# The first pair of an attention and experts block, set up chunk by chunk, with its own places for row maxima and projections

**Profiler page.** The page is one execution under the profiler, slowest core; times in us unless marked ns, Lnnn a source line. Parts: engine busy times, 40 slices in busy tenths (PEclk is TensorE's granted clock), DMA queues, the critical chain, the costliest instruction groups (busy, mean ns, idle before and its releaser), DMA issues.

```text
span 799.0 us, 27816 instructions
## 1 busy us (share of the span) xinstructions
PE 770.7 (96%) x11373; PEld 506.8 (63%) x11373; DVE 599.1 (75%) x1556; ACT 469.0 (59%) x811; POOL 620.8 (78%) x632
## 2 busy tenths in 40 slices
PE   6899999999999999999999999999999999889996
PEld 2255766566656665666566656665666678767674
DVE  4878787878787878687868786878687733787787
ACT  4346666665666666656666666666656683335552
POOL 6778899889989998999899889988999993123443
PEclk9699999999999999999999999999999999989999
DMA  4620404040404040404041304120423300000000
GB/s 145 134 63 2 95 2 104 2 94 2 104 2 94 4 102 3 94 14 92 2 95 28 78 2 94 42 65 8 88 52 74 104 3 2 2 2 2 15 14 28
DMA packets 18797, 39.02 MB, mean 49 GB/s; under 512 B 2720, under 2 KB 10304, under 8 KB 18560
## 3 DMA queue, kind: packets, MB, share of 16 engines
q1 hardware_dynamic: 16624, 35.68, 20.1%
q10 hardware_dynamic: 2064, 1.70, 0.7%
HBM read 5.53 MB, written 1.05 MB: 8 GB/s over the span
## 4 chain that ended last, share of the span: by engine, by line
PE 74%; issue 11%; POOL 8%; DVE 2%; ACT 0%; POOLq 0%; DVEq 0%; ACTq 0%
PE bank L588 14%; PE bank L591 14%; PE bank L542 10%; PE bank L605 10%; PE bank L619 8%; PE bank L609 8%; POOL prob_lo L1330 4%; POOL prob_lo L1310 4%; PE bank L490 2%; PE bank L492 2%; PE bank L491 2%; PE bank L590 2%; PE bank L553 2%; DVE part_max L1006 1%; PE bank L548 0%
## 5 line engine op out<-in xcount | busy, mean ns | idle before, releaser
L1310 POOL TENSOR_TENSOR prob_lo<-prob 128x512 f16<-128x512 f32 (+1 forms) x576 | 556.8, 996 | 69.2 <-ACT prob L839 66.1
L839 ACT ACTIVATE prob<-bank 128x512 f32<-128x512 f32 (+1 forms) x576 | 329.0, 574 | 225.8 <-PE bank L591 214.6
L1006 DVE TENSOR_REDUCE part_max<-bank 128x1 f32<-128x512 f32 x384 | 238.1, 682 | 49.9 <-PE bank L542 48.2
L588 PE MATMUL bank<-ops 128*128 128x512 f16 (+3 forms) x640 | 222.3, 347 | 0.3 <-ACT prob L839 0.3
L591 PE MATMUL bank<-ops 128*128 128x512 f16 (+3 forms) x640 | 219.2, 348 | 0.0
L605 PEld LDWEIGHTS bank<-v_ext,prob 128*128 128x128 bf16 x2176 | 128.0, 98 | 113.3 <-issue 33.7
L605 PE MATMUL bank<-v_ext,prob 128*128 128x65 f16 x2176 | 162.0, 194 | 0.7 <-ACT prob L839 0.7
L619 PE MATMUL bank<-v_ext,prob_lo 128*128 128x65 f16 x2176 | 160.2, 194 | 1.0 <-POOL prob_lo L1310 1.0
L609 PE MATMUL bank<-v_ext,prob 128*128 128x64 f16 x2176 | 160.2, 193 | 0.0
L1003 DVE CUSTOM_DVE_ANT_0 bank<-bank,wide_max 128x128 f32<-128x128 f32 (+3 forms) x256 | 117.9, 522 | 13.7 <-PE bank L542 12.2
L619 PEld LDWEIGHTS bank<-v_ext,prob_lo 128*128 128x128 f16 x2176 | 104.9, 98 | 1.5 <-POOL prob_lo L1310 1.4
(11 more groups left out here) (165 smaller groups left out, 1173.7 us busy)
## 6 DMA issues: line engine op xcount, KB each, us to landing
ops<-pair_qk SPq DMA_DIRECT2D x62, 256.0 KB, 4.4
ops<-pair_qk SPq DMA_DIRECT2D x15, 512.0 KB, 4.6
w2T<-pair_qk SPq DMA_DIRECT2D x8, 256.0 KB, 5.7
w1T<-pair_qk SPq DMA_DIRECT2D x7, 256.0 KB, 6.0
w_cur<-w_all ACTq DMA_DIRECT2D x7, 192.0 KB, 4.9
x_sb<-in_L_attn_x_dram SPq DMA_DIRECT2D x4, 256.0 KB, 4.5
oT<-in_L_attn_w_kv_up_dram SPq DMA_DIRECT2D x1, 1024.0 KB, 8.2
ops<-pair_qk SPq DMA_DIRECT2D x8, 128.0 KB, 2.9
```

Of the source, the lines that this page charges most:

```text
L588: nc.tensor.matmul(part, ops[h][:, KA, keys], ops[h][:, QA, qs], start=True, stop=False)
L839: nc.scalar.activation(prob[:, n % RING, 0:width], score_bank[n % 2][:, 0:width], ACT.Exp).then_inc(exps, 1)
L1006: ins = nc.vector.tensor_reduce(part_max[:, t, g:g + 1], src[:, 0:n], AX.X, ALU.max)
L1310: nc.gpsimd.tensor_tensor(prob_lo[:, n % RING, 0:width], src, hi_of(src), ALU.subtract).then_inc(lo_pool, 1)
```

**Timings so far.**

| what | value |
|---|---|
| measured, median of 3 | 800.2 us (799.04 to 801.58) |
| the profiled execution's own time | 800.74 us |
| its span | 799.0 us |
| mean granted TensorE clock | 0.985 of full |
| TensorE busy | 770.7 us (96%), 11373 matmuls |
| VectorE busy | 599.1 us (75%), 1556 instructions |
| ScalarE busy | 469.0 us (59%) |
| GpSimd busy | 620.8 us (78%) |

**Task.**

```python
def attention(x, w_kv_down, w_kv_up, w_q, w_out):      # x: 1 x 2048 x 128
    kv = (x @ w_kv_down) @ w_kv_up
    k, v = kv[..., :HD], kv[..., HD:]                   # HD = 16 * 64
    q = (x @ w_q)
    att = einsum('bqhd,bkhd->bhqk', q, k) * 64 ** -0.5
    att = softmax(where(causal, att, -inf))
    return einsum('bhqk,bkhd->bqhd', att, v) @ w_out

def experts(x, W1, b1, W2, b2, Wg, bg):                 # 8 experts, hidden 256
    w, idx = top_k(x @ Wg.T + bg, 2)
    w = softmax(w)
    y = relu(x @ W1[e].T + b1[e]) @ W2[e].T + b2[e]     # for each e
    return sum over e of y[e] * (w where e was chosen)

x = layernorm(x + attention(x))
x = layernorm(x + experts(x))
```

**Modification.** The first head's set-up is put in an order of its own. Each chunk of x is followed by its latent, q and k; the maxima of the first 12 tiles come in fours between the chunks; four more stand before the steps. The other 24 maxima of the first head are put in six batches at its own steps 0, 2, 5, 7, 8 and 10. In the set-up the projections use the score and accumulator banks too, so that eight banks are in use there. The first 20 maxima read q and k straight from the projected tile instead of from the copies made by DMA. Six of the eight low parts of the first q and k go to GpSimd, for which ScalarE writes a second, scaled float32 copy. The low part of the weights of all pairs goes from GpSimd to VectorE, at steps 6, 8 and 10. Two memsets go from GpSimd to VectorE, and those of half width are written as float32. The rest of the first head's row is copied in two parts of 4 tiles, at steps 4 and 13. The second head's maxima start at step 14 instead of 9, still every third step; its row is copied in three parts (8, 4 and 4 tiles, at steps 22, 31 and 43) instead of two (20 and 40). The v of the second head moves from steps 6 and 7 to 11 and 12, and the q and k of the second pair from steps 13 to 34 to steps 15 to 36. For all later heads the places stay. ScalarE, GpSimd and SyncE are unrolled like the others.

The diff, cut to its core (what is left out renames arguments, or moves the same statement):

```diff
@@ -70,7 +70,9 @@
 POOL_SHARE = 100, 100
 ACCS = 2 * NCH
 CONSTS = 9
+ROTATING = 4
 WORK_BANKS = 4
+SPLIT = ("x", "latent", "qk", "v", "turn", "experts", "gate")
...
@@ -86,47 +88,57 @@
...
+EARLY = sum(t < NT // 2 for t, _ in MAXES)
+SET_UP = EARLY + BATCH
+SETUP_LO_ON_POOL = (("q", 1), ("k", 1), ("q", 2), ("k", 2), ("q", 3), ("k", 3))
+FIRST_DIRECT = 20
+FIRST_MAX_AT = (0, 2, 5, 7, 8, 10)
+FIRST_ROWS_AT = ((4, 8), (13, 12))
+SECOND_FIRST_MAX = 14
+SECOND_ROWS_AT = ((22, 0, 8), (31, 8, 4), (43, 12, 4))
+FIRST_V_AT = (11, 12)
+SECOND_QK_AT = (15, 18, 21, 24, 27, 30, 33, 36)
+ALL = PAIRS * UB
+
+
+def max_of(p, h, i):
...
+    t, g = MAXES[i]
+    return "max", p, h, t, g, i
...
+STEPS = [[] for _ in range(ALL + LEAD)]
+for _k, _n in enumerate(FIRST_MAX_AT):
+    STEPS[_n] += [max_of(0, 0, i) for i in range(SET_UP + _k * BATCH, SET_UP + (_k + 1) * BATCH)]
+for _n, _t in FIRST_ROWS_AT:
+    STEPS[_n].append(("row", 0, 0, _t, TPC))
+for _p in range(PAIRS):
+    for _phase in range(2):
+        _last = _p == PAIRS - 1
+        if _last and _phase:
...
-            steps[NU + 3 + 4 * i].append(("experts", i))
-        steps[NU + 33].append(("gate",))
+        _at, _of, _head = _p * UB + _phase * NU, _p + _phase, 1 - _phase
+        _nth = 2 * _p + _phase
+        for _half in range(2):
+            STEPS[_at + (V_AT if _nth else FIRST_V_AT)[_half]].append(("v", _of, _head, _half))
+        for _k in range(len(MAXES) // BATCH):
+            STEPS[_at + (FIRST_MAX if _nth else SECOND_FIRST_MAX) + APART * _k] += \
...
+        for _n, _t, _count in ((ROW_AT[0], 0, NT // 2), (ROW_AT[1], NT // 2, NT // 2)) if _nth else SECOND_ROWS_AT:
+            STEPS[_at + _n].append(("row", _of, _head, _t, _count))
...
+        for _i, _n in enumerate(QK_AT if _p else SECOND_QK_AT):
+            STEPS[_p * UB + _n].append(("qk", _p + 1, "qk"[_i // NCH], _i % NCH))
...
@@ -134,29 +146,46 @@
...
+SETUP_ORDER = [[("x", 0)], [("x", 1)], [("latent", 0)], [("qk", 0, "q", 0)], [("qk", 0, "k", 0)], [("latent", 1)],
+               [max_of(0, 0, i) for i in range(4)], [("x", 2)], [("qk", 0, "q", 1)], [("qk", 0, "k", 1)],
+               [max_of(0, 0, i) for i in range(4, 8)], [("latent", 2)], [("x", 3)], [("qk", 0, "q", 2)],
+               [max_of(0, 0, i) for i in range(8, 12)], [("qk", 0, "k", 2)], [("latent", 3)], [("qk", 0, "q", 3)],
+               [("row", 0, 0, 0, NT // 2)], [("v", 0, 0, 0)], [max_of(0, 0, i) for i in range(12, 16)],
+               [("qk", 0, "k", 3)], [("v", 0, 0, 1)]]
+
+
...
+            if n < len(setup) and w[0] in SPLIT and others >= ROTATING:
+                b = ROTATING + (others + 2) % ROTATING
+                others += 1
+            elif n < len(setup) and w[0] in SPLIT:
+                b = others
+                others += 1
+            else:
+                b = rotate % ROTATING
+                rotate += 1
             if w[0] == "max":
...
@@ -256,7 +261,7 @@
...
-        score_bank, work_bank, acc_bank = bank[0:2], bank[2:2 + WORK_BANKS], bank[2 + WORK_BANKS:8]
+        score_bank, work_bank, acc_bank = bank[0:2], bank[2:2 + WORK_BANKS] + bank[0:2] + bank[2 + WORK_BANKS:8], bank[2 + WORK_BANKS:8]
...
@@ -293,6 +298,7 @@
...
+        first_scaled = oT[:, 0, 4 * T:4 * T + 2 * CH * len(SETUP_LO_ON_POOL)].bitcast(F32).rearrange("p (i t) -> p i t", t=CH)
...
@@ -403,79 +417,68 @@
...
+            rows, half = slice(0, HD), [slice(0, T // 2), slice(T // 2, T)]
+            wait_hi(sp, "qk", 0, "k", 1)
+            sp.dma_start(k_twin_first[HD:P, half[0]], pair_qk[rows, 2, half[0]]).then_inc(for_max[0], DMA)
+            wait_free(sp, "qk", 0, "q", 0)
+            wait_free(sp, "qk", 0, "k", 0)
+            sp.wait_ge(first_lo, 2)
+            sp.dma_start(ops[0][rows, QA:KA + 1, half[0]], pair_qk[rows, 0:3, half[0]]).then_inc(for_score_early, DMA)
+            sp.dma_start(ops[0][HD:P, QA:KA + 1:2, half[0]], pair_qk[rows, 0:4:3, half[0]]).then_inc(for_score_early, DMA)
+            sp.dma_start(ops[0][rows, KBS, half[0]], pair_qk[rows, 2, half[0]]).then_inc(for_score_early, DMA)
             sp.wait_ge(consts, CONSTS)
-            for half, steps in enumerate((SETUP_STEPS, LEAD_STEPS)):
...
+            sp.wait_ge(zeroed, 2)
+            wait_free(sp, "row", 0, 0, 0, NT // 2)
+            sp.dma_start(ops[0][MROW:MROW + 1, QB, half[0]].rearrange("o (t q) -> o t q", t=NT // 2), max_rows[:, :]).then_inc(row_in[0], DMA)
+            wait_hi(sp, "qk", 0, "k", 3)
+            sp.dma_start(k_twin_first[HD:P, half[1]], pair_qk[rows, 2, half[1]]).then_inc(for_max[0], DMA)
+            sp.dma_start(ops[0][HD:P, QA, half[1]], pair_qk[rows, 0, half[1]]).then_inc(for_max[0], DMA)
+            sp.wait_ge(first_lo, 6)
+            sp.dma_start(ops[0][rows, QA:KA + 1, half[1]], pair_qk[rows, 0:3, half[1]]).then_inc(for_score[0], DMA)
+            sp.dma_start(ops[0][HD:P, KA, half[1]], pair_qk[rows, 3, half[1]]).then_inc(for_score[0], DMA)
+            sp.dma_start(ops[0][rows, KBS, half[1]], pair_qk[rows, 2, half[1]]).then_inc(for_score[0], DMA)
+            lay_out_for_max(1, for_max[1], k_twin[1])
+            lay_out_for_score(1, for_score[1])
...
-            with sp.Fori(0, PAIRS - 1) as p:
-                pair(p, BODY_STEPS, False)
-            pair(PAIRS - 1, LAST_STEPS, True)
...
@@ -511,46 +509,55 @@
...
                 elif kind == "max":
-                    _, h, t, g, i = w[:5]
-
-                    if is_first(w) and i in (0, EARLY):
-                        pe.wait_ge(for_max[0] if i else for_max_early, FOR_MAX)
-                    elif i == 0:
-                        pe.wait_ge(for_max[h], (p + 1) * FOR_MAX)
+                    _, p, h, t, g, i = w
                     n = min(CH, (t + 1) * P - g * CH)
-                    r = slice(HD, P) if i % 2 else slice(0, HD)
-                    keys = ops[h][:, KA, :] if i % 2 == 0 else k_twin_first if is_first(w) else k_twin[h]
-                    last = nc.tensor.matmul(dst[:, 0:n], ops[h][r, QA, t * P:(t + 1) * P], keys[r, g * CH:g * CH + n],
+                    if p + h == 0 and (i < FIRST_DIRECT or i % 2 == 0):
+                        wait_hi(pe, "qk", 0, "q", t // TPC)
+                        wait_hi(pe, "qk", 0, "k", g)
+                        r, queries, keys = slice(0, HD), pair_qk[:, 0, :], pair_qk[:, 2, :]
+                    else:
+                        if i == (0 if p + h else FIRST_DIRECT + 1):
+                            pe.wait_ge(for_max[h], (p + 1) * FOR_MAX)
+                        r = slice(HD, P) if i % 2 else slice(0, HD)
+                        queries = ops[h][:, QA, :]
+                        keys = ops[h][:, KA, :] if i % 2 == 0 else k_twin[h] if p + h else k_twin_first
+                    last = nc.tensor.matmul(dst[:, 0:n], queries[r, t * P:(t + 1) * P], keys[r, g * CH:g * CH + n],
                                             start=True, stop=True)
                 elif kind == "row":
...
@@ -564,23 +571,24 @@
...
+                if n < 2:
+                    pe.wait_ge(work_free[ROTATING + n], SETUP_BANK[ROTATING + n])
+                else:
+                    pe.wait_ge(exps, n - 1)
+                if n == 0:
+                    pe.wait_ge(for_score_early, FOR_SCORE)
+                elif i == 0:
+                    pe.wait_ge(for_score[h], (p + 1) * FOR_SCORE)
+                if n == MID:
+                    pe.wait_ge(for_max[0], FOR_MAX)
+                    pe.wait_ge(for_score[0], FOR_SCORE)
+                if opens(n) and (c == 0 or row_dmas(p, h, c * TPC) > row_dmas(p, h, (c - 1) * TPC)):
+                    pe.wait_ge(row_in[h], row_dmas(p, h, c * TPC) * DMA)
                 for kb, j, at in parts:
...
+            for n, row in enumerate([[]] + STEP_ITEMS, -1):
+                if n + 1 < ALL:
+                    score(n + 1)
+                row = groups(row)
+                for item in (item for group in row[:1] for item in group):
...
@@ -827,58 +825,57 @@
...
+                if kind == "qk" and p == 0 and (which, g) in SETUP_LO_ON_POOL:
+                    nc.scalar.activation(first_scaled[:, SETUP_LO_ON_POOL.index((which, g)), :], src, ACT.Copy, scale=scale) \
+                        .then_inc(work_free[item.bank], 1)
+                if kind == "v" and (h, half) == (1, 1) and p < PAIRS - 1:
+                    if p == 0:
+                        act.wait_ge(split_rest, 3)
+                    act.dma_start(w_cur[:, :, :], w_all[:, p + 1, :, :]).then_inc(w_loaded, DMA)
+
...
+            for row in SETUP_ITEMS:
                 for item in row:
                     if item.work[0] in SPLIT:
-                        do_work(0, item, 0, None)
-            split_all()
-            far = UB + LEAD + 1
-            steps_of(0, [[]] + LEAD_STEPS, -1, far)
-            act.wait_ge(split_rest, 3)
-            with act.Fori(0, PAIRS - 1) as p:
-                steps_of(p, BODY_STEPS, LEAD, far)
-            steps_of(PAIRS - 1, LAST_STEPS, LEAD, UB)
...
@@ -954,6 +951,8 @@
...
```

(161 more changed lines are left out.)

347 lines of the change are left out of this document (141 added, 206 removed).

**Predicted.** The prediction took VectorE to bound the set-up and TensorE to bound from about 50 us on. Regained VectorE idle time less costs, 5 + 8 - 3 = 10 us, gave 790 us, range 784 to 796 us, faster with 0.92.

**Effect.** The kernel now needs 0.74% less time.

The changed kernel takes 795.17 us (median of 4, 793.65 to 796.06) against 799.83 us for the kernel before (median of 4 runs, one more than the 800.2 us above rest on; 799.04 to 801.58): a ratio of 0.9926, 95% interval 0.9908 to 0.9943, so 5.9 us less (0.74% of 799.83; 4.6 to 7.4 us by the interval; the medians alone lie 4.7 us apart).

A forecast was written before the change was run, and what follows sets the result against it.

The forecast's parts named there:

- The first half of the row: First head's set-up: written after 12 maxima instead of 16, at about 25 us, nine earlier than 33.70 us.
- 5 us early: Early stretch of the set-up, VectorE busy for 6.13 of 10 us: some 5 us of idle time expected back.
- 8 us of slack: First head's 36 steps, VectorE busy at 8.57 of 10 us in the profile: another 8 us expected from slack.
- Six low parts leaving VectorE: Six low parts of 0.686 us leave VectorE, counted as -4.1 us of its work.
- Three weight parts: Three weight parts of double width come to VectorE, adding about 4 us to its work.
- Steps 14 to 41: Second head's batches start five steps later, making these steps VectorE-bound for about 2 us.
- The weights of pair 2: They take 4.9 us to land and are fetched three steps before use: a cost of about 1 us.
- Unrolling: Unrolling the other engines was to change nothing where TensorE is full.
- The slower outcome: Crowded VectorE in steps 0 to 14 stalls TensorE, second head's row passes step 35: 803 us; slower had chance 0.04.
- 3 us of costs: Steps 14 to 41 VectorE-bound, about 2 us, plus pair 2's late weights, about 1 us; subtracted from the gain.

**Why the change gained, and why only about half of what was forecast.**

**The main cause.** Scores begin earlier. Each of the 576 units of scores has one exponential, so these mark the progress. The first starts at 27.6 us instead of 37.9, and TensorE, which is full from step 14 to the end of the heads (26.70 of 26.78 us up to unit 36), keeps what it gains at the start except for what its own later steps take back. Three runs show that a delay of the start stays. With four banks of PSUM in the set-up instead of eight, a start 4.3 us later made the last exponential 4.2 us later, at the same clocks. With eight maxima moved ahead of the scores, a start 4.9 us later made it 4.7 us later, of which some 1.8 us are a half-clock stretch of that run (an estimate from its clock of 0.77 over 7.99 us). With TensorE made to wait, before the fifth maximum, for the copies of q and k, the start was back at 37.8 us, the last exponential came 11.3 us later, and the kernel took 1.0060 of the time before instead of 0.9926.

No single edit owns the early start. It takes maxima between the chunks that read the projected q and k directly (undone by the wait: 10.2 us later), eight maxima put off to steps 0 and 2 (moved back ahead of the scores: 4.9 us) and the eight banks (with four: 4.3 us). These are more than 10.4 us together, so they depend on each other. No run tries the direct reads with the old order. On VectorE the earlier start is 7.1 us less work ahead of it (18.53 us instead of 25.60) and 3.3 us less idle time.

**What took half of it back.** After the start the rest of the change costs 5 us: 10.4 us are gained at the first exponential and 5.3 us at the last. With the wait for the copies it cost 6 us: the first exponential started when it did before (37.8 against 37.9 us), and the last was 6.0 us later than before, 1.2 us of it in a stretch that ran at a lower clock than in the change. The trace places the loss. The gain is 14.5 us at the ninth unit of scores and 8.3 us at the 15th, because steps 5 to 10 now hold three parts of the weights (1.56, 1.21 and 1.22 us) and batches of maxima that the kernel before had done in its first nine units; VectorE is busy for 12.51 of 12.79 us and TensorE stands waiting for banks. The timeline of VectorE in the changed kernel:

```profile
37.47 1.56 DVE L951 SCALAR_TENSOR_TENSOR w_all<-oT,w_all 128x1024 f16<-128x1024 f32 x1
38.95 4.86 DVE L1008 TENSOR_REDUCE part_max<-bank 128x1 f32<-128x512 f32 x8
43.73 1.21 DVE L951 SCALAR_TENSOR_TENSOR w_all<-oT,w_all 128x1024 f16<-128x1024 f32 x1
```

and TensorE's in the same stretch, where a maximum waits for a bank behind that first part of the weights:

```profile
39.69 0.39 PE L548 MATMUL bank<-pair_qk 64*128 64x512 f16 x1 [1.00 <-DVE part_max L1008]
```

Then 3.6 us go between the 37th and the 47th unit, where the first head passes into the second: 2.35 us are longer busy time of TensorE, where two batches of maxima and a projection of the second head's set-up come later than before, and 1.26 us are waiting. With the accumulator normalised ahead of the maxima at those two steps this stretch took 12.00 us instead of 13.19.

**The steps of the prediction, one by one.**

- The first half of the row was put at about 25 us, nine earlier. Right: 23.90 against 33.70 us.
- The gain was to be VectorE's idle time, 5 us early and 8 us of slack in the first head's 36 steps. This is the step that failed. The 8 us didn't follow from the row it named: 1.43 us free in 10, over 36 steps of about 1.02 us, are 5.3 us. As bookkeeping idle time does add up: up to unit 46 VectorE is idle for 25.40 us before and 18.25 us after, 7.15 us less, and has 2.09 us more to do, which makes the 5.1 us. But early it was 3.3 us (12.35 against 9.06 before the first exponential), and in the rest 3.9 us, not 8. And as a cause it was wrong: in steps 14 to 36 TensorE was already full before (27.16 of 27.16 us), so VectorE's free time there held nothing to be won, and work at fixed steps can't be brought forward. With eight maxima ahead of the scores VectorE sat idle for 4.65 us at once. The slack had to be counted only where TensorE waited.
- Six low parts leaving VectorE were counted at 4.1 us. The work did leave, but it wasn't worth that: put back, they made the last exponential 0.8 us later and the start 0.1 us, since they fitted in idle time of VectorE.
- Three weight parts were to cost VectorE about 4 us. They take 3.99 us. With the columns of pairs 2 to 7 moved to steps 16 to 22, 1.9 us were freed in units 8 to 14 and 1.35 us were lost again in units 14 to 36. No run takes them off VectorE.
- Steps 14 to 41 were to be VectorE-bound for 2 us. The sign was right, size and cause weren't: nothing up to unit 36, then 3.6 us, most of them TensorE's own postponed work.
- The weights of pair 2 were to come late, 1 us. Nothing: the projection of that pair starts at 51.40 us and TensorE is busy without a break.
- Unrolling was to change nothing. The trace bears it out for the later heads, though no run undid it alone: the gain is 5.1 us at unit 46 and 5.3 us at the end of the heads.
- The slower outcome that was thought of had crowded VectorE steps stalling TensorE. That part did come, 6.2 us in units 8 to 14, but the earlier start was larger.

That the time fell in the range is in part luck. The low parts (4.1 us saved) and the weight parts (4 us added) cancelled in the sum, and both were too large: 0.8 us for the first, and 0.6 us net for moving most of the second. What was left in it was too high: 5 and 8 us of idle time where 3.3 and 3.9 us were found, against 3 us of costs where 2.1 us more work of VectorE was. So a forecast of 10 us less stood against 5.9 us measured (5.3 us up to the last exponential).

**The copies of q and k.** The page of the profile has 4.4 us for a copy of 256 KB, before and after. The Trainium skill, "DMA: Bandwidth & Descriptors", section "Anatomy of one DMA", fits a DMA issued by GpSimd with about 2.0 us plus its bytes over 436 GB/s; an estimate from that page for 256 KB is 2.6 us. These copies go from SBUF to SBUF and are issued by SyncE one behind the other, so that figure doesn't carry over to them, and the measured one is used. The 10.6 us that TensorE waited in the run that was made to wait hold more than a copy: the low parts and the issue of the three copies lie in them too.

**What to carry to other kernels.**

Where one engine walks through fixed steps and is full later on, what counts in the set-up is when that engine can begin; look for the one copy or bank that its first result waits for, and for work that can be done without it. Here a helper engine's idle time was worth something only in stretches where the bounding engine waited for it: count slack there and not over the whole stage, and don't expect a helper to work ahead if its items are tied to the other's steps. Work postponed to get an early start is paid where it lands; here 9.5 of 14.5 us were given back, so spread it over steps where both engines have room, and keep what frees an accumulator ahead of it.

**What the runs showed of the hardware.**

In these traces TensorE's clock fell where it waited again and again between short pieces of work. In the kernel before it was granted half (1.2 GHz) for 13.7 us of the set-up, from 27.4 to 41.1 us, while TensorE waited for banks between single matmuls of maxima; in the changed kernel only for 3.4 us (from 42.1 us), again where maxima had waited for VectorE. With eight maxima moved ahead of the scores it ran at half from about 29 to about 36 us, behind another row of such maxima. It did not fall each time: with the low parts back on VectorE it stayed at 1.00 in units 8 to 14, where the change had 0.87 and VectorE was as full. A matmul of 512 columns starts 0.43 us after the last at half clock (at 42.61 us of the changed kernel) and 0.22 us at full. By the Trainium skill, "TensorE: Matmul & The Clock Gate", section "Wait — 56ns, not 53.3ns?", these are 426.7 and 215.7 ns; the trace agrees. Up to about 11 us (13.5 us in the kernel before) these matmuls also start 0.43 us apart, though the profile shows a granted clock of 1.00 there, so the spacing is worth a look beside that column. In the part of the experts, which is the same in both, the granted clock was 0.96 in one profiled execution and 0.99 in the other, and 1.8 us of difference go with it, so a gain of a few microseconds is better read at a point ahead of that part than from the span.
